# Feed-forward weights turned behind the last expert product, more banks at attention's ends, batch 1's rows added by GpSimd

## What was changed

The seven turns leave the last chunk and stand behind it on TensorE and ScalarE. The gather is issued by SyncE instead of ScalarE. GpSimd adds the gathered rows of batch 1 too, ahead of those of 2 and 3, and VectorE only takes their statistics. The transposes and query products of batch 0's opening alternate between banks 6 and 7, and the steps at the end of an attention have banks of their own (0 and 1 for the transposes, 2 and 3 for the output products). Of the second attention's value projections two instead of four lie among the first attention's end steps, and they use banks 4 to 7.

```diff
--- before.py
+++ after.py
@@ -134,7 +134,7 @@
 
 
 V_PADS = 7
-VALUES_IN_END = [("on", NB - 1, 3), ("Ta", NB - 1, 0), ("Ta", NB - 1, 1), ("O", NB - 1, 0)]
+VALUES_IN_END = [("on", NB - 1, 3), ("Ta", NB - 1, 1)]
 END = [("on", NB - 1, 3), ("Ta", NB - 1, 0), ("Ta", NB - 1, 1), ("O0", NB - 1, 0), ("O", NB - 1, 0), ("O0", NB - 1, 1), ("O", NB - 1, 1)]
 
 
@@ -165,6 +165,19 @@
 CTX_HIGH = {n: i + 1 for i, n in enumerate(n for n in CTX if n[0] == "kc")}
 LATE_VALUES = {n: i + 1 for i, n in enumerate(n for n in CTX if n[1] >= 2)}
 LATE = {n: i + 1 for i, n in enumerate(n for n in opening(0) if n[0] == "kc" and n[1] >= 2 or n[0] == "vc" and n[1] >= 2 and n[2] == 1)}
+
+
+def misc_bank(name):
+
+    if name in END:
+        return {"on": 7, "Ta": name[2], "O0": 2 + name[2], "O": 2 + name[2]}[name[0]]
+    return 6 if name[2] == 1 and name[0] in ("Tx", "Q") and name[1] == 0 else 7
+
+
+def last_in_bank(L, name):
+
+    earlier = [n for n in MISC_LIST[:MISCS[L, name] - 1] if misc_bank(n[1]) == misc_bank(name)]
+    return earlier[-1] if earlier else None
 
 
 def bank(L, name):
@@ -509,6 +522,12 @@
                     sp.wait_ge(s("d_mask"), 1)
                     sp.dma_start(mask_dram[0:NB, :], maskbias[:, :]).then_inc(s("mask_put"), 16)
                     keep_keys(0, 0)
+                if L:
+                    for i in range(2):
+                        sp.wait_ge(s(f"eo_put{i}"), 64 * NE // 2)
+                    for b in range(NB):
+                        for k in range(2):
+                            sp.dma_start(gbuf[b][:, k, :, :], eo_v[b, k]).then_inc(s(f"taken{b}"), 16)
                 keep(L, 0, 0)
                 if L == 0:
                     sp.wait_ge(s("mask_put"), 16)
@@ -648,7 +667,7 @@
 
                 def combine(b):
                     g.wait_ge(s(f"taken{b}"), 32)
-                    rows, done = x_res[:, TB * b:TB * (b + 1), :], 4 * (b - 2)
+                    rows, done = x_res[:, TB * b:TB * (b + 1), :], 4 * (b - 1)
                     share = cT_b.rearrange("p k n -> p (k n)").rearrange("p (t d) -> p t d", d=D)
                     for k in range(2):
                         nc.gpsimd.tensor_tensor(share, gbuf[b][:, k], wts[:, k, TB * b:TB * (b + 1)].unsqueeze(2).broadcast_to([P, TB, D]), ALU.mult).then_inc(s("p_cmb"), 1)
@@ -661,6 +680,8 @@
                     nc.gpsimd.tensor_tensor(rows, rows, bo[L][:, :].unsqueeze(1).broadcast_to([P, TB, D]), ALU.add).then_inc(s("p_bias"), 1)
                 if L == 0:
                     late_contexts()
+                else:
+                    combine(1)
                 g.wait_ge(s("d_rstd"), 5 if L else 2)
                 g.wait_ge(s("d_xn0"), TB * (L + 1))
                 for b in range(1, NB):
@@ -752,7 +773,7 @@
                 for j in range(2):
                     tile = 2 * half + j
                     for k in range(KD):
-                        ins = nc.tensor.matmul(ps[:, n % 4, j * D:(j + 1) * D], cT_four[b][:, k, tile * P:(tile + 1) * P], wvT[1][:, k, :],
+                        ins = nc.tensor.matmul(ps[:, 4 + n % 4, j * D:(j + 1) * D], cT_four[b][:, k, tile * P:(tile + 1) * P], wvT[1][:, k, :],
                                                start=k == 0, stop=k == KD - 1)
                 ins.then_inc(s("pe_kv"), 1)
 
@@ -761,6 +782,8 @@
                 b, m = n // 2, n % 2
                 if n >= 2:
                     pe.wait_ge(s("d_kv"), n - 1)
+                else:
+                    pe.wait_ge(s("a_v1"), 7 + n)
                 for k in range(KD):
                     ins = nc.tensor.matmul(ps[:, 6 + m, :], wkT[1][:, k, m * P:(m + 1) * P], cT_four[b][:, k, :], start=k == 0, stop=k == KD - 1)
                 ins.then_inc(s("pe_kv"), 1)
@@ -768,9 +791,8 @@
             def attention(L):
                 def misc_free(name):
 
-                    i = MISCS[L, name]
-                    if i > 1:
-                        last = MISC_LIST[i - 2]
+                    last = last_in_bank(L, name)
+                    if last:
                         if last in DVE_MISCS:
                             pe.wait_ge(s("d_misc"), DVE_MISCS[last])
                         else:
@@ -789,7 +811,7 @@
                 def step(name):
 
                     kind, b, i = name
-                    out = ps[:, MISC, :]
+                    out = ps[:, misc_bank(name), :]
                     if kind == "Tx":
                         if b == 0:
                             pe.wait_ge(s("d_xn0"), TB * (L + 1))
@@ -846,6 +868,8 @@
                         return
                     if b >= 2 and LATE_VALUES[name] > 1:
                         pe.wait_ge(s("a_vc"), LATE_VALUES[name] - 1)
+                    elif b >= 2:
+                        pe.wait_ge(s("d_misc"), DVE_MISCS[0, ("Q", 0, 1)])
                     if kind == "vc" and b == 1:
                         pe.wait_ge(s("d_ctx"), CTX["vc", 0, i])
                     if kind == "kc":
@@ -948,8 +972,6 @@
                 for k in range(KD):
                     if gp >= 2:
                         pe.wait_ge(s("a_mt"), 2 * (gp - 2) + k + 1)
-                    else:
-                        pe.wait_ge(s("a_v1"), 6 + 2 * gp)
                     pe.wait_ge(s("d_xna"), TB * (gp + 1))
                     for t in range(TB):
                         ins = nc.tensor.transpose(ps[:, 2 * (gp % 2) + k, t * P:(t + 1) * P], xn_all[:, TB * gp + t, k * P:(k + 1) * P], ident[:, :])
@@ -1037,8 +1059,6 @@
                         up(c, i, f + 2)
                     elif rest:
                         up(c + 1, 1 - i, f + 2 - NF)
-                    if rest == 0 and f < len(TURNS):
-                        turn_weights(f)
                 if rest == 2:
                     rows(i, cc + 1)
             rows(0, 0)
@@ -1052,6 +1072,8 @@
             chunk(NE - 2, 0, NE // 2 - 1, rest=1)
             chunk(NE - 1, 1, NE // 2 - 1, rest=0)
 
+            for n in range(len(TURNS)):
+                turn_weights(n)
             pe.wait_ge(s("d_eo"), NE + 1)
             pe.wait_ge(s("a_wq"), len(TURNS))
 
@@ -1139,7 +1161,7 @@
                     act.wait_ge(s("p_setup"), V_PADS + 4)
                 if b >= 2:
                     act.wait_ge(s(f"v1_put{b % 2}"), 16)
-                nc.scalar.copy(v_two[b % 2][:, 2 * half:2 * half + 2, :, 0:DH], ps[:, n % 4, :].rearrange("p (t h c) -> p t h c", t=2, c=DH)).then_inc(s("a_v1"), 1)
+                nc.scalar.copy(v_two[b % 2][:, 2 * half:2 * half + 2, :, 0:DH], ps[:, 4 + n % 4, :].rearrange("p (t h c) -> p t h c", t=2, c=DH)).then_inc(s("a_v1"), 1)
 
             def later_key(n):
 
@@ -1285,8 +1307,6 @@
                         split(c + 1, 1 - i, cc + i, f - 2)
                     if f == (4 if isinstance(c, int) and c == 0 else 1) and not last:
                         rows(c + 1, 1 - i)
-                    if last and f < len(TURNS):
-                        turn_weights(f)
 
             def turn_weights(n):
 
@@ -1321,11 +1341,8 @@
             chunk(NE - 2, 0, NE // 2 - 1)
             chunk(NE - 1, 1, NE // 2 - 1, last=True)
             take(NE, 0, NE // 2)
-            for i in range(2):
-                act.wait_ge(s(f"eo_put{i}"), 64 * NE // 2)
-            for b in range(NB):
-                for k in range(2):
-                    act.dma_start(gbuf[b][:, k, :, :], eo_v[b, k]).then_inc(s(f"taken{b}"), 16)
+            for n in range(len(TURNS)):
+                turn_weights(n)
 
             attention(1)
             root(6)
@@ -1426,7 +1443,7 @@
 
                     _, b, m = name
                     dve.wait_ge(s("a_qk"), HIGHS[L, name])
-                    v.scalar_tensor_tensor(out=qk[:, m, 1, :].bitcast(F32R), in0=ps[:, MISC, :], scalar=bq[L][:, m:m + 1], in1=qk[:, m, 0, :],
+                    v.scalar_tensor_tensor(out=qk[:, m, 1, :].bitcast(F32R), in0=ps[:, misc_bank(name), :], scalar=bq[L][:, m:m + 1], in1=qk[:, m, 0, :],
                                            op0=ALU.add, op1=ALU.subtract).then_inc(s("d_misc"), 1)
 
                 def context(name):
@@ -1476,7 +1493,7 @@
                     dve.wait_ge(s("pe_misc"), MISCS[L, name])
                     dve.wait_ge(s("p_bias"), L * NB + b + 1)
                     rows = x_res[:, b * TB + 2 * i:b * TB + 2 * i + 2, :].rearrange("p t d -> p (t d)")
-                    v.scalar_tensor_tensor(out=rows, in0=ps[:, MISC, :], scalar=gates[:, L:L + 1], in1=rows,
+                    v.scalar_tensor_tensor(out=rows, in0=ps[:, misc_bank(name), :], scalar=gates[:, L:L + 1], in1=rows,
                                            op0=ALU.mult, op1=ALU.add).then_inc(s("d_misc"), 1)
 
                 def all_of(names):
@@ -1522,8 +1539,9 @@
                     else:
                         all_of([name])
                     if L and name == ("Q", 0, 1):
+                        dve.wait_ge(s("p_cmb"), 4)
                         for i in range(TB, 2 * TB):
-                            combine(i)
+                            tile_stats(i)
```

(2 more changed lines are left out.)

## What the kernel has to compute

```python
x = x + tanh(g_xattn[0]) * L0_xattn(layernorm(x), ctx, ctx, mask)
x = x + tanh(g_ffn[0]) * L0_ffn(layernorm(x))       # top 2 of 8 experts
x = x + tanh(g_xattn[1]) * L1_xattn(layernorm(x), ctx, ctx)
x = x + tanh(g_ffn[1]) * L1_ffn(layernorm(x))       # fake-quantised gate, up, down
...
# L0_ffn: the 4096 chosen (row, expert) pairs are sorted and cut in 8 chunks of 512
h = gelu(einsum('ecd,edf->ecf', chunks, W1), approximate=False)
eo = einsum('ecf,efd->ecd', h, W2).reshape(S, Ds)
out = zeros((N, Ds)).at[rev].add(eo * sw[:, None])
...
# L1_ffn: weights are scaled by row, rounded and clipped
scale = max(abs(w), axis=1, keepdims=True) / 127
wq = clip(round(w / scale), -128, 127) * scale
```

## The kernel as it stood

| | before |
|---|---|
| median of 3 runs | 984.16 us (981.25 to 984.89) |
| profiled execution: time, span | 979.63 us, 977.9 us |
| PE busy | 783.1 us, 80% |
| DVE busy | 632.1 us, 65% |
| ACT busy | 520.3 us, 53% |
| POOL busy | 181.9 us, 19% |
| granted TensorE clock, mean | 0.897 |

### Profiler output for the unedited kernel

The page is one execution under the profiler, slowest core; times in us unless marked ns, Lnnn a source line. Parts: engine busy times, 40 slices in busy tenths (PEclk is TensorE's granted clock), DMA queues, the critical chain, the costliest instruction groups (busy, mean ns, idle before and its releaser), DMA issues.

```text
span 977.9 us, 11802 instructions
## 1 busy us (share of the span) xinstructions
PE 783.1 (80%) x4186; PEld 418.9 (43%) x4186; DVE 632.1 (65%) x1027; ACT 520.3 (53%) x736; POOL 181.9 (19%) x153
## 2 busy tenths in 40 slices
PE   6798989999989628999999661369889999983655
PEld 3333333433347416788888440123233333322324
DVE  6576788888705477655555203497788788815684
ACT  2145677677763405676677320116567776771543
POOL 1162020000010047533311101090220000000204
PEclk9878899999999859999999975659799999996787
DMA  8863433353038754333330226412144343000002
GB/s 279 251 246 88 111 94 107 86 143 99 2 133 333 283 158 129 129 130 130 129 107 22 108 47 191 132 25 65 43 90 142 99 141 90 11 1 0 1 0 87
DMA packets 57097, 109.06 MB, mean 112 GB/s; under 512 B 7962, under 2 KB 30234, under 8 KB 55507
## 3 DMA queue, kind: packets, MB, share of 16 engines
q1 hardware_dynamic: 48386, 94.98, 31.6%
q0 software_dynamic: 3072, 8.39, 2.7%
q10 hardware_dynamic: 5584, 4.98, 1.6%
HBM read 67.95 MB, written 39.86 MB: 110 GB/s over the span
## 4 chain that ended last, share of the span: by engine, by line
PE 62%; DVE 19%; ACT 7%; DMA 4%; issue 3%; POOL 2%; SPq 1%; POOLq 0%; ACTq 0%; DVEq 0%
PE ps L897 11%; PE ps L881 9%; PE ps L998 7%; PE ps L1009 6%; PE ps L870 6%; DVE arena L1455 5%; PE ps L806 3%; PE ps L816 3%; PE ps L1010 3%; ACT arena L1210 3%; PE ps L829 2%; PE ps L824 1%; PE ps L765 1%; DVE k_stack L1695 1%; DVE stats L1381 1%
## 5 line engine op out<-in xcount | busy, mean ns | idle before, releaser
L1455 DVE TENSOR_REDUCE arena<-ps 128x2 f32<-128x1024 f32 x256 | 310.2, 1222 | 84.3 <-PE ps L870 80.2
L1210 ACT ACTIVATE arena<-ps 128x1024 f32<-128x1024 f32 x256 | 259.8, 1023 | 97.8 <-PE ps L881 97.3
L897 PE MATMUL ps<-arena 128*32 128x512 f32 x1024 | 142.4, 629 | 6.8 <-ACT arena L1210 6.3
L881 PE MATMUL ps<-q_stack,k_stack 51*128 51x512 f32 x512 | 130.2, 509 | 7.1 <-DVE arena L1455 6.7
L870 PE MATMUL ps<-k_stack,q_stack 49*128 49x512 f32 x512 | 115.5, 453 | 25.2 <-DVE arena L1455 7.7
L1009 PE MATMUL ps<-q_stack,k_stack 128*128 128x512 f32 x256 | 97.9, 415 | 25.9 <-DVE k_stack L1695 23.7
L1695 DVE TENSOR_TENSOR k_stack<-arena,k_stack 128x512 fp32r<-128x512 f32 x64 | 48.2, 753 | 102.4 <-ACT k_stack L1279 102.4
L881 PEld LDWEIGHTS ps<-q_stack,k_stack 51*128 51x128 f32 x512 | 49.0, 189 | 144.2 <-issue 118.2
L998 PE MATMUL ps<-k_stack,q_stack 128*128 128x512 f32 x384 | 102.7, 405 | 2.4 <-DVE k_stack L1678 2.4
L998 PEld LDWEIGHTS ps<-k_stack,q_stack 128*128 128x128 f32 x384 | 70.3, 195 | 17.6 <-DVE k_stack L1678 2.8
L870 PEld LDWEIGHTS ps<-k_stack,q_stack 49*128 49x128 f32 x512 | 52.0, 201 | 51.3 <-issue 19.1
(11 more groups left out here) (218 smaller groups left out, 999.8 us busy)
## 6 DMA issues: line engine op xcount, KB each, us to landing
arena<-L_ffn_W SPq DMA_DIRECT2D x16, 1024.0 KB, 8.4
q_stack<-q_parts SPq DMA_DIRECT2D x64, 192.0 KB
k_stack<-k_parts SPq DMA_DIRECT2D x64, 192.0 KB
q_parts<-arena SPq DMA_DIRECT2D x16, 512.0 KB, 2.8
values<-arena SPq DMA_DIRECT2D x6, 1024.0 KB, 5.5
arena<-values SPq DMA_DIRECT2D x6, 1024.0 KB, 6.5
arena<-ctxT SPq DMA_DIRECT2D x8, 512.0 KB, 5.2
k_parts<-arena SPq DMA_DIRECT2D x8, 512.0 KB, 5.3
```

The costliest lines, as they stand in the source:

```text
L881: ins = nc.tensor.matmul(ps[:, bank(L, name) + i, :], ks[rows, u, pr, k * P:(k + 1) * P], qs[rows, u, pr, :], start=True, stop=True)
L897: ins = nc.tensor.matmul(ps[GW * j:GW * (j + 1), PV, :], v_augs[b % 2][:, k, HU * u + j, :], pt[:, k, j, :], start=k == 0, stop=k == TB - 1)
L1210: nc.scalar.activation(pt[:, k, pr:HU:HP, :], ps[:, bank(L, name):bank(L, name) + 2, :], ACT.Exp, scale=DH ** -0.5).then_inc(s("a_pair"), 1)
L1455: v.tensor_reduce(nmax[:, pr:HU:HP, qt], ps[:, bank(L, name):bank(L, name) + 2, :], axis=AX.X, op=ALU.max, negate=True).then_inc(s("d_pair ...
```

## Measured

Faster: a run takes 2.9% less time than it did.

The changed kernel took 954.86 us (948.04 to 956.33, 4 runs) against 982.70 us for the kernel before (977.53 to 984.89, 4 runs); the ratio is 0.971, with a 95% interval of 0.965 to 0.977. In a later comparison it was 0.967 (0.959 to 0.975). The profiled execution, 956.33 us with a span of 954.3 us, was the longest of its four. The ratios leave out single executions in a slower state, which the medians and ranges include, and one of these (952.74 us) is the profiled one of the kernel with GpSimd's adding put later.

A forecast was written before the change was run, and what follows sets the result against it. The prediction took the last chunk to be bound by one engine waiting for another, not by a full TensorE. Its terms 26.5 + 4.9 + 1.7 + 0.8 = 33.9 us gave 950 us from 984.16, range 944 to 958.

The forecast's parts named there:

- the term of 4.9 us for the second attention's opening: Behind the gather: with GpSimd adding batch 1's rows and no bank wait, maxima start with the scores, 4.9 us won.
- the 0.8 us for the first opening: At the first attention's opening: separate banks save up to 0.8 us.
- Forecast for the chunk: Last expert chunk: moving the turns out wins 26.5 us, 25.9 from the steps and 0.6 from the clock.
- 25.9 forecast: Last chunk's seven steps: 20.9 us without the turns instead of 46.8, so 25.9 us saved.
- 0.6 forecast: Last products of the last chunk: 0.6 us saved because they no longer run at the lower clock.
- The turns themselves: Behind the last chunk: the seven turns are free in the wait where TensorE had nothing to do for 23.5 us.
- The scatter and the gather behind it: Behind the last expert product: SyncE issues the gather as early as ScalarE did, no gain.
- The step that failed: Second attention's opening: GpSimd adds batch 1's rows, the second query product skips a 1.65 us bank wait; 4.9 us won.
- Banks at the second attention's end: At the second attention's end: separate banks save about 1.7 us.
- The first attention's end: There the value products only change places and the root still waits for the sixth: nothing won.
- The fear that the clock would stay low into the second attention: From the gather on: granted clock 0.50 stays low, costing over 34 us, kernel ends at 990; little chance (slower: 0.01).

## Afterwards

### Why the prediction was right, and where it missed

The forecast was 950 us (944 to 958), and the changed kernel, measured twice, had medians of 954.86 and 949.99 us. That the second median meets the forecast to 0.01 us is luck: the term of 4.9 us for the second attention's opening came out as a loss of some 1 us in both profiles and the 0.8 us for the first opening as nothing, while in the second profile the part ahead of the last chunk, where nothing was forecast but that 0.8, was 3.4 us shorter than in the kernel before (537.79 against 541.19).

**The main cause is the turning of the weights, taken out of the last expert chunk.** Between two hidden blocks TensorE first made the up product, then the turned weight; ScalarE had to copy that before the next gelu, and TensorE's down product waited for what followed the gelu. One step in the kernel before, from the up product (L998) over the turned weight (L1028), its copy, gelu, high part and low part to the down product (L1009):

```profile
570.13 1.53 PE L998 MATMUL ps<-k_stack,q_stack 128*128 128x512 f32 x6
...
571.50 0.62 PE L1028 MATMUL ps<-ident_bf,arena 128*128 128x128 bf16 x8
572.16 1.01 ACT L1301 COPY dT<-ps 128x1024 bf16<-128x1024 bf16 x1 [4.33 <-PE ps L1028]
573.07 0.60 ACT L1276 ACTIVATE arena<-ps 128x512 f32<-128x512 f32 x1
573.70 0.62 ACT L1279 CAST k_stack<-arena 128x512 fp32r<-128x512 f32 x1
574.35 0.69 DVE L1695 TENSOR_TENSOR k_stack<-arena,k_stack 128x512 fp32r<-128x512 f32 x1 [5.80 <-ACT k_stack L1279]
...
575.10 0.79 PE L1009 MATMUL ps<-q_stack,k_stack 128*128 128x512 f32 x1 [2.98 <-DVE k_stack L1695]
```

The seven steps took 46.8 us together, 6.7 each (6.2 where the granted clock was 1.00), instead of 2.79. With the turns alone moved the kernel took 957.11 us beside 981.41; with everything but that move it took 978.48. So the move brings 24.3 us by itself. The rest brings 2.9 us without the move, and 2.3 or 7.1 on top of it (957.11 against 954.86 and 949.99). Forecast for the chunk were 26.5 us; its stretch fell from 50.40 to 23.08 us, 27.3. Of these, 26.1 lie in the steps (25.9 forecast) and 1.3 behind the last one (0.6 forecast). The forecast gave all 25.9 to the waits, but the granted clock had fallen too: it was 0.72 over 560 to 592 us in the kernel before and 1.00 through the whole chunk after. From the two longest steps (7.57 and 8.06 us against 6.2) and the 1.3 us behind them I estimate that some 4 of the 27 us came with the lower clock. It is a rough estimate, as the turned weights differ in size. The turns themselves went into time in which TensorE waited for the gather, as forecast.

**The scatter and the gather behind it: forecast as unchanged, 0.5 to 1.9 us lost with SyncE issuing.** SyncE stacks the next keys as the last up product ends. In the kernel before that lay 12 us ahead of the scatter (the key stacking is issued from 580.67, the scatter from 593.10 us), now 6 us (567.63 and 573.87). Around the scatter's start, in 569 to 577 us, the DMA engines are full (share 1.04); in the kernel before, in 588 to 596 us, their share was 0.19. The scattered rows land in 4.3 us instead of 2.6. The issuing engine is not what costs: with ScalarE still issuing the gather, in the kernel with the turns alone moved, 2.1 us were lost up to the first gathered row, and with SyncE issuing but the turns left in the chunk nothing was lost (13.35 against 13.33 us, rows landed in 2.6). That the key stacking is what fills the DMA engines fits this, but no run moved it alone.

**The step that failed: GpSimd adds batch 1's rows for nothing, and the maxima start 4.9 us earlier.** The additions behind the second query product did vanish, and the stretch from the first normalised row to the first maxima fell by the 4.9 us. Of these, 2.9 came without GpSimd's help (22.60 to 19.74 us where VectorE still added batch 1's rows). But GpSimd works at the same time as VectorE's own additions for batch 0, and these were held: those that met it took some 2 us instead of 0.48, and it took 13.3 us instead of 7.5 up to the first normalised row. From the first gathered row to the first maxima the sum is 0.9 us lost, not 4.9 won. With GpSimd started only behind batch 0's normalisation the additions took 0.48 us again, the stretch 25.4 us instead of 31.0 (4.7 under the kernel before, close to the 4.9 forecast), and the kernel 943.12 us. With VectorE adding the rows as before, the stretch was 27.2 us and the kernel took 946.02. So the split of the work was sound and its place was wrong. How much of the loss reaches the end of the kernel is open: from the taking of the seventh chunk's rows to the end the two profiles of the changed kernel took 405.0 and 408.5 us, the one with GpSimd started later 405.0, the one with VectorE adding 405.6. What the forecast left out is what GpSimd's instructions do to VectorE's when they overlap. The Trainium skill, GPSIMD Engine Reference, section 1 (Specifications), says that GpSimd's SBUF interfaces are shared with VectorE and that VectorE instructions with two SBUF inputs contend for them. The trace agrees: the additions, with two inputs, are stretched from 0.48 to 2.00 us, and the statistics, with one, stay at 0.43. The same line names instructions in a 2-port perf mode as well; whether the one-input tensor_scalar below is in that mode no run here shows.

The trace of the kernel before had the effect already, at another place. This tensor_scalar over 128x16 takes 0.18 us as a rule, and 2.14 us beside an addition of GpSimd's:

```profile
655.45 2.35 POOL L656 TENSOR_TENSOR x_res<-x_res,arena 128x1024 f32<-128x1024 f32 x1
655.69 2.14 DVE L1460 TENSOR_SCALAR arena<-arena 128x16 fp32r<-128x16 f32 x1
```

**Banks at the second attention's end: forecast 1.7, measured 2.4, and 4.6 in the pair of profiles.** From the last head's reciprocal to the first row of the last normalisation it took 16.41 us before and 11.79 after. With the turns alone moved, and so with one bank, it took 14.16. The other 2.2 us are the clock, granted at 0.66 over 879 to 889 us in the kernel before and at 1.00 in the other two: in the kernel before the second group of transposes took 1.09 us and the first output products 3.75, with the turns alone 0.63 and 1.97. The banks remove the waits of 0.77 us between transposes and 0.94 ahead of the last output product.

**The first opening: forecast up to 0.8 us won, nothing won.** The second query product ran 0.7 us earlier (20.61 instead of 21.35), but the first scores wait for a DMA: they started at 30.61 and 30.81 us in the two profiles with one bank, and between 31.25 and 32.33 us in the five with two, so 0.4 to 1.7 us were lost there. Why the DMA came later is open. **The first attention's end: forecast nothing,** and from the end of its last product of weights and values to the taking of the seventh chunk's rows it took 255.2 us before and 256.0 after.

**What was left over is the clock.** In the first profile of the changed kernel the granted clock was 0.83 over 50 to 150 us, in its second 0.95, with the same code, and the seventh chunk's rows were taken at 549.28 and at 537.79 us. TensorE was busy for 90 of those 100 us in both, so by an estimate (90 times 0.12 / 0.95) the clock can account for about 11 of these 11.5 us, and they are larger than every term of the sum but the first. A cost of the change itself in the first part is not excluded: with GpSimd's adding put later, which has the same code up to there, the clock over 50 to 150 us was 0.88 as in the kernel before, and the point was reached at 545.84 instead of 541.19 us. The fear that the clock would stay low into the second attention did not come true: in the first profile it was 0.93 over 650 to 700 us and 1.00 over 700 to 800.

### What to carry to other kernels

A small piece of other work put between two blocks of a pipeline costs its waits, not its busy time: seven turned weights, with copies of 0.36 to 1.01 us, cost 27 us, since they tied one engine's next block to another's last instruction, and the clock fell while TensorE waited. Such work belongs where the engines wait for something else. Before rows are given to GpSimd, look at which instructions of VectorE run beside it: the same additions won 1.8 us over leaving them to VectorE when they were started behind its own work for batch 0, and lost 3.8 us beside it (25.4 and 31.0 us against 27.2 from the first gathered row to the first maxima; 25.4 and 27.2 are from one profile each). Up to the end of the kernel the order of the three is not settled by these runs.

### What was not expected of the hardware

VectorE's scalar_tensor_tensor over 128x256 f32 with both tensors in SBUF took 0.47 or 0.48 us alone and 1.72 to 2.44 us beside a GpSimd tensor_tensor over 128x1024 f32 (1.89 to 2.40 us), in both profiles of the changed kernel. Tiny ones with no PSUM operand were held too: a tensor_tensor over 128x4 took 1.93 us instead of 0.16 in the second profile, a tensor_scalar over 128x4 1.32 instead of 0.17 in the first. The statistics over 128x256 (0.43) were not. Maxima read from PSUM (1.23 us) ran beside GpSimd's additions without being stretched. The scattered rows landed in 4.3 us instead of 2.6 when the DMA engines were full around the scatter's start (share 1.04 against 0.19).
